# A fused macaron block: experts fed with centred rows, the deviation applied behind the second layer, other places for transposes and for constant matmuls

### What does this kernel compute?

```python
x = x + 0.5 * _L0_ffn_ref(_layernorm(x, axis=-1), L0_ffn_Wg, L0_ffn_w1, L0_ffn_w2)
x = x + _L0_attn_ref(_layernorm(x, axis=-1), ...)
x = x + 0.5 * _L0_ffn_ref(_layernorm(x, axis=-1), L0_ffn_Wg, L0_ffn_w1, L0_ffn_w2)
```

```python
h = jax.nn.relu(jnp.einsum('ecm,emf->ecf', dispatched, w1))     # 128 -> 512
expert_out = jnp.einsum('ecf,efm->ecm', h, w2)                  # 512 -> 128
combined = gathered * (gates_s * valid)[:, None]
```

### Which lines change?

Six things are changed, all in how the two expert layers begin and run and in what PE does at their borders.

1. Rows are only centred before the transposes (`centre_slots` replaces `normalize_slots`); the spread (variance plus eps) is written after the centring. The deviation is applied at the output: in the first layer `keep_expert` multiplies where it copied, in the second it goes into the gate's weight (`weigh_slots`, one more two-column multiplication). `slot_spread` and `slot_rstd` have four buffers instead of two, and the power waits for the output of four experts ago.
2. The transposes of expert n+2 stand in the middle of `expert_out(n)`, ahead of the second half of the tokens, instead of ahead of the last two matmuls.
3. The first expert of a layer is begun alone: its transposes, half its input layer, then the transposes of the second expert, then the rest. DVE centres expert 0 before it measures expert 1. POOL issues the gathers of experts 0 to 3 ahead of the first powers.
4. The residual of the last batch is added in two parts: POOL adds the first 64 features once their two quads are done, DVE the others.
5. Constant matmuls: 48 ahead of the first expert layer; 4, 14, 4 and 16 in the gaps of the hand-over; 110 instead of 90 ahead of the second expert layer.
6. `find_y_rows` waits for its predecessor.

```diff
-        def normalize_slots(dve, n, k):
-            dve.wait_ge(slot_rstd_ready, n + 1)
+        def centre_slots(dve, n, k):
             for s in range(ST):
                 i = nc.vector.tensor_scalar(slot_xn[:, k % 2, s, :], slot_rows[:, k, s, 0:D],
-                                            slot_moments[:, k % 2, s, 0:1], slot_rstd[:, k % 2, s:s + 1],
-                                            ALU.subtract, ALU.mult)
+                                            slot_moments[:, k % 2, s, 0:1], None, ALU.subtract)
             i.then_inc(slot_xn_ready, 1)
+            nc.vector.tensor_scalar(slot_spread[:, k, :], slot_moments[:, k % 2, :, 1], EPS, None, ALU.add
+                                    ).then_inc(slot_moments_ready, 1)
...
         def keep_expert(dve, n):
             k = n % UNROLL
+            dve.wait_ge(slot_rstd_ready, n + 1)
             dve.wait_ge(y_placed, n + 1)
             wait_rows(dve, n)
-            nc.vector.tensor_copy(new_rows[:, k, :, 0:D],
-                                  psum[:, 6 + k % 2, 0:ST * D].rearrange("p (s d) -> p s d", s=ST)).then_inc(y_used, 1)
+            nc.vector.tensor_tensor(new_rows[:, k, :, 0:D],
+                                    psum[:, 6 + k % 2, 0:ST * D].rearrange("p (s d) -> p s d", s=ST),
+                                    slot_rstd[:, k, :].unsqueeze(2).broadcast_to([P, ST, D]), ALU.mult
+                                    ).then_inc(y_used, 1)
...
         def invert_slot_deviation(pool, n, k):
             pool.wait_ge(slot_moments_ready, n + 1)
-            if n >= EXPERTS + 2:
-                pool.wait_ge(slot_exp_ready, n - EXPERTS - 1)
+            if n >= UNROLL:
+                pool.wait_ge(y_used, n - UNROLL + 1)
...
         def weigh_slots(dve, n):
...
+            nc.vector.tensor_tensor(slot_inverse[:, :], slot_inverse[:, :], slot_rows[:, k, :, D + 1], ALU.mult
+                                    ).then_inc(weight_step, 1)
+            dve.wait_ge(weight_step, step + 3)
+            dve.wait_ge(slot_rstd_ready, n + 1)
+            nc.vector.tensor_tensor(slot_weight[:, :], slot_inverse[:, :], slot_rstd[:, k, :], ALU.mult
+                                    ).then_inc(weight_step, 1)
...
-                    if turn_next and (s, c) == (ST - 1, FC - 2):
+                    if turn_next and (s, c) == (ST - 1, 0):
                         turn_slots(pe, n + 2, (k + 2) % UNROLL)
...
         def pool_first_experts(pool):
             gather_slots(pool, 0)
             gather_slots(pool, 1)
+            gather_slots(pool, 2)
+            gather_slots(pool, 3)
             invert_slot_deviation(pool, 0, 0)
-            gather_slots(pool, 2)
             invert_slot_deviation(pool, 1, 1)
-            gather_slots(pool, 3)
...
         def pe_experts(pe, layer):
             turn_slots(pe, first, 0)
-            turn_slots(pe, first + 1, 1)
-            expert_in(pe, first)
+            expert_in(pe, first, first + 1)
...
+        def add_early_residual(pool, b):
+            wait_residual(pool, b, 2)
+            nc.gpsimd.tensor_tensor(stage[:, b % 2, :, 0:D // 2], x1_rows[:, b % 4, :, 0:D // 2],
+                                    attended[:, :, 0:D // 2], ALU.add).then_inc(early_residual, 1)
+        def add_late_residual(dve, b):
+            wait_residual(dve, b, QUADS)
+            dve.wait_ge(early_residual, 1)
+            nc.vector.tensor_tensor(stage[:, b % 2, :, D // 2:D], x1_rows[:, b % 4, :, D // 2:],
+                                    attended[:, :, D // 2:], ALU.add).then_inc(x2_ready, 1)
...
+            keep_array_busy(pe, 48, 0)
             pe_experts(pe, 0)
...
+            keep_array_busy(pe, 4, 2)
             turn_sums(pe, ALL_PAIRS - 1)
+            keep_array_busy(pe, 14, 2)
             turn_tokens(pe, LAST_ROUTED, s, BENCH["tokens", BATCH - 1])
+            keep_array_busy(pe, 4, 2)
             gate_logits(pe, LAST_ROUTED, s, BENCH["logits", BATCH - 1])
+            keep_array_busy(pe, 16, 2)
             count_places(pe, LAST_ROUTED, BENCH["counts", BATCH - 1])
-            keep_array_busy(pe, 90, 2)
+            keep_array_busy(pe, 110, 2)
             pe_experts(pe, 1)
```

57 lines of the change are left out of this document (32 added, 25 removed).

### What does the profiler show before the change?

How to read it: one execution, slowest core, us unless ns; L and a number is a source line. 1 busy time by engine, 2 the same in 40 slices (tenths; PEclk the granted TensorE clock), 3 DMA queues, 4 the chain that set the end, 5 groups by cost and what they waited for, 6 DMA issues and landing times. The chain is left out here.

```text
span 669.0 us, 13048 instructions
## 1 busy us (share of the span) xinstructions
PE 587.1 (88%) x4891; PEld 305.8 (46%) x4891; DVE 446.6 (67%) x933; ACT 374.1 (56%) x515; POOL 395.4 (59%) x629
## 2 busy tenths in 40 slices
PE   4638768899879999998998998999999997889992
PEld 4627657777312333332332333333333332778881
DVE  5834434336969788886886887888899961246651
ACT  1113222201258887886786787887887886044440
POOL 1174657254856775976876876965843423226663
PEclk9759988999879999998999999999999999779996
DMA  9513587314312042142142143141141100114430
GB/s 267 184 35 95 158 154 185 103 48 144 112 60 76 29 140 73 45 140 75 38 137 85 32 139 89 35 134 60 49 155 49 41 19 28 40 52 128 130 87 21
DMA packets 59792, 61.42 MB, mean 92 GB/s; under 512 B 7670, under 2 KB 45327, under 8 KB 59730
## 3 DMA queue, kind: packets, MB, share of 16 engines
q1 hardware_dynamic: 47593, 44.67, 22.1%
q10 hardware_dynamic: 8041, 7.75, 4.5%
q0 software_dynamic: 4096, 8.18, 4.4%
HBM read 37.04 MB, written 23.66 MB: 91 GB/s over the span
## 5 line engine op out<-in xcount | busy, mean ns | idle before, releaser
L1358 DVE TENSOR_REDUCE neg_max<-psum 128x2 f32<-128x1024 f32 x256 | 305.7, 1219 | 52.0 <-PE psum L1346 48.7
L1423 ACT ACTIVATE probs<-psum 128x1024 f32<-128x1024 f32 x256 | 260.7, 1024 | 64.0 <-PE psum L1414 56.3
L1437 PE MATMUL psum<-probs,v_ring 128*32 128x256 f32 x2048 | 165.2, 395 | 1.6 <-ACT probs L1423 1.6
L1414 PE MATMUL psum<-q_ring,k_ring 51*128 51x512 bf16 x512 | 100.8, 390 | 4.7 <-DVE neg_max L1358 4.4
L1346 PE MATMUL psum<-k_ring,q_ring 48*128 48x512 bf16 x512 | 99.8, 388 | 3.1 <-ACT probs L1423 1.2
L1414 PEld LDWEIGHTS psum<-q_ring,k_ring 51*128 51x128 bf16 x512 | 24.6, 93 | 111.9 <-issue 70.9
L1437 PEld LDWEIGHTS psum<-probs,v_ring 128*32 128x32 f32 x2048 | 40.8, 109 | 73.5 <-issue 52.3
L799 PE MATMUL psum<-slot_xn_t,w_ring 128*128 128x256 f32 x256 | 71.8, 431 | 0.4
L817 PE MATMUL psum<-w_sb,hidden 128*128 128x128 f32 x512 | 67.7, 278 | 0.0
L817 PEld LDWEIGHTS psum<-w_sb,hidden 128*128 128x128 f32 x512 | 65.5, 195 | 1.8
L830 ACT ACTIVATE hidden<-psum 128x512 f32<-128x512 f32 x64 | 38.2, 597 | 45.5 <-PE psum L799 45.5
(11 more groups left out here) (180 smaller groups left out, 673.1 us busy)
## 6 DMA issues: line engine op xcount, KB each, us to landing
w_ring<-w SPq DMA_DIRECT2D x32, 256.0 KB, 2.6
q_ring<-qk_rows SPq DMA_DIRECT2D x64, 96.0 KB
k_ring<-qk_rows SPq DMA_DIRECT2D x62, 96.0 KB
qk_rows<-parts SPq DMA_DIRECT2D x15, 384.0 KB, 2.6
qk_rows<-parts SPq DMA_DIRECT2D x15, 256.0 KB, 2.9
slots<-empty ACTq DMA_DIRECT2D x1, 2336.0 KB, 21.4
slot_rows<-slots SPq DMA_DIRECT2D x16, 146.0 KB, 2.3
probs<-x SPq DMA_DIRECT2D x8, 256.0 KB, 5.2
```

What stands on the lines that cost most here:

```text
L1358: nc.vector.tensor_reduce(neg_max[:, q % 2, :, j], psum[:, bank:bank + 2, :], AX.X, ALU.max, negate=True).then_inc(max_used, 1)
L1414: i = nc.tensor.matmul(psum[:, ring_bank(("scores", q, j)) + par, :], k_ring[rows, g, pair, tile * P:(tile + 1) * P], q_ring[rows, g, pair ...
L1423: nc.scalar.activation(probs[:, tile, 2 * pair:2 * pair + 2, :], psum[:, bank:bank + 2, :], ACT.Exp, scale=SCALE).then_inc(scores_used, 1)
L1437: i = nc.tensor.matmul(psum[32 * head:32 * head + 32, BENCH["weighed", pair], columns], v_ring[:, q % QUADS, tile, head, :], probs[:, tile ...
```

### How long did it take before?

| | us |
|---|---|
| runs before | 668.2, 673.38, 673.08; median 673.08 |
| the profiled execution | 670.86 |
| its span, first to last instruction | 669.0 |
| PE busy | 587.1 (88%) |
| DVE busy | 446.6 (67%) |
| ACT busy | 374.1 (56%) |
| POOL busy | 395.4 (59%) |

### What was expected?

PE waiting at the first layer's start, in its loop and stall, and at the hand-over was taken as the bound. Gains of 14.2, 1.7, 3.6 and 3.6 sum to 23.1: 670.86 to 647.8, forecast 649 us, range 641 to 661.

### Faster or slower?

The kernel now needs 2.9% less time.

The changed kernel takes 656.69 us (median of four runs, 649.32 to 661.69) against 672.73 in the same session: ratio 0.971, 95% interval 0.966 to 0.977. Forecast were 649 us in a range of 641 to 661: the forecast was 7.7 us too low, inside that range but outside the 643 to 655 that the prediction gave its own case. The profiled execution is the quickest of the four: 649.32 us, span 647.5.

What follows compares the result with a forecast made beforehand.

Steps and rivals of the forecast that it cites:

- start, to output 0: Start of first expert layer: centring expert 0 at once and full-clock input layers bring its output forward, −5.3 us.
- loop, to the clearing write: First layer's experts: POOL's power leaves DVE's path, so the clearing write goes out near 77, −5.9 us more.
- write to rows, given back: First layer's stall: both gather halves now follow the clearing write, rows come 13.5 us after it, 1.7 us given back.
- rows to layer end: First layer after the stall: POOL's loops of 3.3 to 5.5 us set the pace, layer ends at 119.3, −4.7 us.
- layer end to attention: Between the first expert layer's end and attention: no change, 0 us.
- hand-over and centring of 16 at once: Attention to second layer: halved residual and fillers holding the clock, −1.7 us; expert 16 centred at once, −1.1 us.
- input layers of 16 and 17: Start of second expert layer: filler of 110 keeps the clock, so they take 3.7 us and not 6.17, −2.5 us.
- second layer: Second expert layer: 3.85 us per expert instead of 4.11, 14 experts × 0.26, −3.6 us.
- gathers eat the loop's gain: Rival, first layer: rows come 16 us or more after the clearing starts, layer gains about 6 us: 657 us, chance 0.2.
- The slower one, a wait inside the output: Rival, second layer: rows late by over 2 us in each of 14 experts, PE stops mid-output: 675 us, chance 0.04.
- The multiplication waits for POOL's power: Rival, first layer: the wait only moves to the output's multiplication and today's pace stays: 665 us, chance 0.06.

Runs made afterwards that it cites:

- power_in_loop: Changed kernel with only the centring undone (DVE waits for POOL's power and normalises before the transposes, outputs copied, old POOL order at the start): 681.85 us, ratio 1.015 to the kernel before.
- late_clear: Changed kernel with the write that clears the slots issued at the start of attention instead of in the first expert layer: 651.23 us, ratio 0.969 to the kernel before.
- groups_clear6: Changed kernel plus gathers two experts earlier, statistics in halves and routing groups behind the gathers; clearing write stays after expert 6: 645.89 us, ratio 0.960 to the kernel before.
- late_early: Changed kernel with the clearing write at the start of attention and POOL's gathers issued two experts earlier: 648.93 us, ratio 0.970.
- no_start_fill: Changed kernel without the 48 constant matmuls ahead of the first expert layer: 655.16 us.
- all_three: Changed kernel plus late clearing write, gathers two experts earlier, statistics in halves, and 50 fp32 constant matmuls while PE waits for the first loads: 649.72 us.
- no_hand_fill: Changed kernel without the hand-over's 4, 14, 4 and 16 constant matmuls, and with 90 instead of 110 before expert 16: 658.27 us, ratio 0.980.
- before_again: The kernel before, unchanged, profiled a second time: 676.00 us.
- turn_late: Changed kernel with only the transposes' place undone, again two passes before the end of the second layer's output: 655.87 us, the changed kernel 658.51 beside it.
- after_again: The changed kernel as it stands, run and profiled a second time: median 658.51 us against 673.47, ratio 0.979.

### Why was the prediction right, and where it was not?

Means over the two profiles of before and the three of after; the clearing write is issued 36.1 and 31.0 us after output 0, and the late rows come 11.6 and 15.0 us behind it. The mechanisms came out in the main; two sizes that came out did so by luck, and they are named below.

| step | forecast | measured |
|---|---|---|
| start, to output 0 | −5.3 | −5.0 |
| loop, to the clearing write | −5.9 | −5.1 |
| write to rows, given back | +1.7 | +3.4 |
| rows to layer end | −4.7 | −4.6 |
| layer end to attention | 0 | +1.0 |
| hand-over and centring of 16 at once | −1.7 − 1.1 | −3.3 |
| input layers of 16 and 17 | −2.5 | −1.1 |
| second layer | −3.6 | −5.1 |
| sum, with attention −0.4 | −23.1 | −20.2 |

*Start and loop.* Right in mechanism and size: centring at once and a full clock in the input layers. The 48 matmuls hold up the transposes by less than 0.4 us and give 1.0 back; most of the gain is the centring (power_in_loop: 16.71). The waits behind the statistics are 1.58 to 1.61 us, forecast 1.5. Behind none of these nine did the pace fall (8 passes in 1.89); in the kernel before it fell, in both profiles, behind the first and the third wait of 2.00 and not behind the second (2.00). The 0.8 that the loop lacks is a wait that the sum did not have: the rows of expert 7 came late, and PE waited 0.93 to 1.33 us.

*Stall.* The forecast of 13.5 us from write to rows was too low: 14.0, 16.0 and 15.0. The direction was the one named, both gathers behind the write (0.1 and 1.6 us behind it in the first profile, forecast 1 to 2.5), and 16 was the upper bound. late_clear and groups_clear6 show that the write is the cause. How long a gather is held varies by 2 us from run to run; why is open.

*After the stall.* The size came out (4.6 for 4.7) by luck, since the mechanism was another: I took POOL for the limit and its pace for cover of PE's cold start. But POOL idled 5.92 us in the stall, and PE sets the pace: its first expert takes 5.7 us, cold, the others 3.73 to 4.3. Where the stall is taken away, POOL does become the limit, through ACT (late_early).

*Layer end to attention.* I let this stretch stand, a term put at nothing without a reason. It is 13.3 to 13.4 and not 12.4: PE waits for normalised rows at 134.46. What is late is the write of the last expert's rows to HBM: POOL, which waits for it, begins its first gather of y 3.8 us after that write's issue, and 2.8 to 2.9 in the kernel before. In no_start_fill and all_three it is 2.7 and 2.9 too, and there the stretch is 12.3 and 12.4. Why the write lands later is open.

*Hand-over.* The four small fillers give 1.4 us (no_hand_fill), forecast 1.5; the residual's half 0.26, forecast 0.27, which no run undoes by itself. The clock never fell there in three profiles. Against the mean of before the two are worth less, 1.25 us up to the first scatter, since in before_again the transposes ran at the full pace (0.63 us and not 1.09). Centring at once gives 1.2, forecast 1.1. The rest of the 3.3, 0.9 us, nobody forecast: SP loads the rows 2.3 us after the last scatter's issue, in the kernel before 3.4 and 3.0, since that scatter lands sooner. Why it does is open.

*Expert 16.* This step came out only in part. I took one profile's 6.17 us as what the kernel before always pays; in the second it paid 3.62. So 2.5 us is a gain in some executions only. And I put the clock down to the longer filler, which is not what holds it (no_hand_fill, power_in_loop).

*Second layer.* The mechanism was right and the size too small: 0.26 per expert, measured 0.38, because I took a steady input layer as 1.83, which held a tenth of waiting (now 1.73). turn_late splits the 5.1 us: 4.0 the place of the transposes, 1.1 the rest of the change.

*The total.* Table and attention differ by up to 6.7 and 4.1 us between profiles of one kernel. That I set the sum against a single execution, whose table came early and whose attention was short, and then against the quickest of after, is why the sum looked exact at first (647.8 for 649.32), which was luck too. The median of after lies 656.69 − 647.8 = 8.9 above the sum: 2.2 that the profile of before stood under its median, 23.1 − 20.2 = 2.9 in the steps, and 3.8 more. That rest stays open: the means of the profiled spans differ by 671.6 − 652.2 = 19.4 us, the medians of the runs by 15 to 16, and five profiles don't settle it.

*Rivals.* That gathers eat the loop's gain gave 657, near the median, but not by its mechanism alone: the layer gained 11.2 us, where that rival has 6 and the forecast 14.2. The slower one, a wait inside the output, is a real danger: it is what happens if the transposes are moved without the centring, at 0.6 us in each expert and with no clock lost behind expert 16, and that kernel is slower than before by 1.5%. The multiplication waits for POOL's power at times (6.5 us in all of the first layer), with no wait of PE behind it.

### What carries over to other kernels?

Move work that PE needs into the middle of a long PE stretch only after taking the other engine's slow step off its path: here, in the second layer, the move alone lost 5.5 us and both together gained 5.1. When a loop is tightened, look for the large transfer and the in-order queue that the faster loop now runs into: a 2.3 MB write issued at 78 us that nothing needed before the first scatter, at 288.8, and a wait for POOL ahead of a copy in ACT's queue. Moving both, with earlier gathers and halved statistics, was worth another 20 us, more than the change itself. Cost a term that rests on a clock that fell once from more than one profile.

### What did the runs show of the hardware?

- A TensorE wait of 2.52 us left the pace of the next matmuls at the full level in one execution, one of 2.69 us halved it in another of the same kernel; waits of 2.00 us in the first layer were followed by a lower pace behind the first and third measured group and not behind the second. The routing's 16 passes took 1.96 or 3.60 us from run to run, at the same place of the program.
- Two indirect gathers issued beside a 2336 KB write of 20 us landed 13.6 and 14.5 us after issue (after_again), the same two 3.4 us after it with the write moved away (late_clear).
- A DVE multiplication out of PSUM by a broadcast column per 128 elements takes the 0.42 us of a plain copy of the 256 columns.
